# Two layer norms of a graph network by statistics instructions, with the rows written by ScalarE

## What was changed

The row means and variances come from one `bn_stats` instruction per node tile (49 per norm, 128x128 each), combined by a few small operations on DVE in three parts: chunks 0 to 2, 3 to 4 and 5 to 6. ScalarE takes the square roots and writes relu((x - mean) * inverse deviation) straight from X, one activation per node tile. In the second norm the statistics of a chunk follow its combining, and ScalarE's writing of parts 1 and 2 stands between its copies of the projected rows; the first four products of P use one pair of PSUM banks in turn, since the others are still in use by the combining. GpSimd's first memset of the sums (AGG) waits until DVE has made its constants.

```diff
@@ -89,6 +89,8 @@
     CP = len(QUADS) * NI
     Q_ORDER = [4, 5, 6, 0, 1, 2, 3]
     QB = 3
+    LN_PARTS = [(0, 3), (3, 5), (5, 7)]
+    ONE_BANK = QB + 1
     assert NI * NB == NT and ITER * SL == NG and NG % 4 == 0 and NT == ITER
     USES = (NG - DG) // RP
     assert DG + 2 * END + 2 * PAIRS * CS == NG and CITER % 2 == 0 and IT % HR == 0
@@ -204,6 +206,7 @@
         fine_iota, h = carve(q_space, h, HH, dt=I16)
 
         rows, a = carve(q_space, a, RP * GT, F)
+        tile_stats, _ = carve(q_space, a, NT, 6)
         onehot, a = carve(q_space, a, max(CD), GE)
         xs, a = carve(q_space, a, F)
         hs, a = carve(q_space, a, F)
@@ -332,9 +335,7 @@
             k.source, k.h_ready, k.stored = sem(f"{name}_source"), sem(f"{name}_h_ready"), sem(f"{name}_stored")
 
         ln_sems = Sems()
-        ln_sems.centred, ln_sems.squared = sem("ln_centred"), sem("ln_squared")
-        ln_sems.squares_used = sem("ln_squares_used")
-        ln_sems.var, ln_sems.root = sem("ln_var"), sem("ln_root")
+        ln_sems.var, ln_sems.root, ln_sems.scaled = sem("ln_var"), sem("ln_root"), sem("ln_scaled")
 
         in_idx, in_x, in_w = sem("in_idx"), ring("in_x", (NI + 1) // 2), sem("in_w")
         iota_done, consts = sem("iota_done"), sem("consts")
@@ -588,14 +589,14 @@
             j0, j1 = SUBS[c % len(SUBS)]
             return Q_ORDER[c // len(SUBS)] * NB + j0, j1 - j0
 
-        def halves(c, n):
-
-            b = 2 + 2 * (c % QB)
+        def halves(c, n, first=False):
+
+            b = 2 if first else 2 + 2 * (c % QB)
             return PS[:, b:b + 2, :].rearrange("p a b -> p (a b)")[:, 0:n * H2].rearrange("p (j f) -> p j f", f=H2)
 
         def p_bank(c):
             j0, j1 = QUADS[c % len(QUADS)]
-            return halves(c, j1 - j0)
+            return halves(c, j1 - j0, c < ONE_BANK)
 
         def q_bank(c):
             return halves(c, pq_tiles(c)[1])
@@ -801,6 +802,7 @@
             nc.gpsimd.memset(ones[:], 1.0)
             nc.gpsimd.memset(ones_bf[:], 1.0)
             nc.gpsimd.memset(zeros, 0.0)
+            pool.wait_ge(consts, 1)
             nc.gpsimd.memset(AGG, 0.0).then_inc(agg_zeroed, 1)
 
             def gather_all(table, row, freed, before, landed, first):
@@ -853,17 +855,24 @@
 
         @block.scalar
         def _(act):
-            def squares(turn):
-
-                for i in range(NI):
-                    act.wait_ge(ln_sems.centred, i + 1 + turn * NI)
-                    if i >= 2:
-                        act.wait_ge(ln_sems.squares_used, i - 1 + turn * NI)
-                    nc.scalar.activation(o_s[:, i % 2, :], node_tiles(H, i), ACT.Square).then_inc(ln_sems.squared, 1)
-                act.wait_ge(ln_sems.var, turn + 1)
-                nc.scalar.activation(stat[:, 3, :], stat[:, 2, :], ACT.Sqrt).then_inc(ln_sems.root, 1)
-
-            squares(0)
+            def deviations(turn, b):
+
+                t = slice(LN_PARTS[b][0] * NB, LN_PARTS[b][1] * NB)
+                act.wait_ge(ln_sems.var, turn * len(LN_PARTS) + b + 1)
+                nc.scalar.activation(stat[:, 3, t], stat[:, 2, t], ACT.Sqrt).then_inc(ln_sems.root, 1)
+
+            def normalize(turn, b, ready):
+
+                act.wait_ge(ln_sems.scaled, turn * len(LN_PARTS) + b + 1)
+                for i in range(*LN_PARTS[b]):
+                    for j in range(i * NB, (i + 1) * NB):
+                        ins = nc.scalar.activation(H[:, j, :], X[:, j, :], ACT.Relu, bias=stat[:, 5, j:j + 1],
+                                                   scale=stat[:, 4, j:j + 1])
+                    ins.then_inc(ready, 1)
+
+            for b in range(len(LN_PARTS)):
+                deviations(0, b)
+                normalize(0, b, ln.source)
 
             for c in range(2):
                 k, n = conv[c], node[c]
@@ -995,11 +1004,6 @@
                     for i in range(NI):
                         act.wait_ge(n.source, i + 1)
                         nc.scalar.activation(node_tiles(H, i), o_s[:, i % 2, :], ACT.Relu).then_inc(n.h_ready, 1)
-                else:
-                    squares(1)
-
-
-            act.wait_ge(sg.rows_zeroed, 16 * NT)
 
             def turned_h(i):
                 act.wait_ge(pq.turned, i + 1)
@@ -1009,16 +1013,30 @@
                 act.wait_ge(dn.rest[0], SPLIT + c + 1)
                 nc.scalar.copy(q_part(c, 1), q_rest(c)).then_inc(dn.part[1], 1)
 
+            def p_rows(i):
+                for c in range(i * len(QUADS), (i + 1) * len(QUADS)):
+                    j0, j1 = QUADS[c % len(QUADS)]
+                    act.wait_ge(pq.product, c + 1)
+                    if i >= 2 and j0 == 0:
+                        act.wait_ge(pq.p_stored[i % 2], 16 * (i // 2))
+                    nc.scalar.copy(p_s[:, i % 2, j0 * H2:j1 * H2].rearrange("p (j f) -> p j f", f=H2), p_bank(c)
+                                   ).then_inc(pq.p_ready, 1)
+
+            deviations(1, 0)
+            normalize(1, 0, node[1].h_ready)
+            deviations(1, 1)
+            act.wait_ge(sg.rows_zeroed, 16 * NT)
             turned_h(0)
-            for c in range(CP):
-                i, (j0, j1) = c // len(QUADS), QUADS[c % len(QUADS)]
-                if j0 == 0 and i + 1 < NI:
+            p_rows_after = {0: 1, 1: 2}
+            for i in range(NI):
+                if i + 1 < NI:
                     turned_h(i + 1)
-                act.wait_ge(pq.product, c + 1)
-                if i >= 2 and j0 == 0:
-                    act.wait_ge(pq.p_stored[i % 2], 16 * (i // 2))
-                nc.scalar.copy(p_s[:, i % 2, j0 * H2:j1 * H2].rearrange("p (j f) -> p j f", f=H2), p_bank(c)
-                               ).then_inc(pq.p_ready, 1)
+                p_rows(i)
+                if i in p_rows_after:
+                    b = p_rows_after[i]
+                    normalize(1, b, node[1].h_ready)
+                    if b + 1 < len(LN_PARTS):
+                        deviations(1, b + 1)
             for c in range(CH):
                 act.wait_ge(pq.product, CP + c + 1)
                 nc.scalar.copy(q_part(c, 0), q_bank(c)).then_inc(dn.part[0], 1)
@@ -1124,35 +1142,43 @@
                 step(v.tensor_scalar(tmp, tmp, -0.5, 1.5, ALU.mult, ALU.add))
                 step(v.tensor_tensor(inv, inv, tmp, ALU.mult))
 
-            def row_sum(i):
-                return v.tensor_reduce(stat[:, 0, i * NB:(i + 1) * NB], X[:, i * NB:(i + 1) * NB, :], AX.X, ALU.add)
-
-            def layer_norm(turn, out_ready):
-
-                step(v.tensor_scalar(stat[:, 1, :], stat[:, 0, :], -1.0 / F, None, ALU.mult))
-                for i in range(NI + 1):
-                    if i < NI:
-                        t = slice(i * NB, (i + 1) * NB)
-                        v.tensor_tensor(H[:, t, :], X[:, t, :], bc(stat[:, 1, t], F), ALU.add).then_inc(ln_sems.centred, 1)
-                    if i >= 1:
-                        dve.wait_ge(ln_sems.squared, i + turn * NI)
-                        v.tensor_reduce(stat[:, 0, (i - 1) * NB:i * NB], as_tiles(o_s[:, (i - 1) % 2, :]), AX.X, ALU.add
-                                        ).then_inc(ln_sems.squares_used, 1)
-                dve.wait_ge(ln_sems.squares_used, NI + turn * NI)
-                v.tensor_scalar(stat[:, 2, :], stat[:, 0, :], 1.0 / F, EPS, ALU.mult, ALU.add).then_inc(ln_sems.var, 1)
-                dve.wait_ge(ln_sems.root, turn + 1)
-                inverse_root(step, stat[:, 2, :], stat[:, 3, :], stat[:, 4, :], stat[:, 5, :])
-                for i in range(NI):
-                    t = slice(i * NB, (i + 1) * NB)
-                    v.scalar_tensor_tensor(H[:, t, :], H[:, t, :], 0.0, bc(stat[:, 4, t], F), ALU.max, ALU.mult
-                                           ).then_inc(out_ready, 1)
-                    yield i
-
-            for i in range(NI):
+            def variance(b):
+
+                t = slice(LN_PARTS[b][0] * NB, LN_PARTS[b][1] * NB)
+                even, odd = tile_stats[:, t, 1:3], tile_stats[:, t, 4:6]
+                v.tensor_tensor(stat[:, 0, t], even[:, :, 0], odd[:, :, 0], ALU.add)
+                v.tensor_tensor(stat[:, 1, t], even[:, :, 0], odd[:, :, 0], ALU.subtract)
+                step(v.tensor_tensor(stat[:, 2, t], even[:, :, 1], odd[:, :, 1], ALU.add))
+                step(v.scalar_tensor_tensor(stat[:, 1, t], stat[:, 1, t], F / 4.0, stat[:, 1, t], ALU.mult, ALU.mult))
+                step(v.tensor_tensor(stat[:, 2, t], stat[:, 2, t], stat[:, 1, t], ALU.add))
+                v.tensor_scalar(stat[:, 2, t], stat[:, 2, t], 1.0 / F, EPS, ALU.mult, ALU.add).then_inc(ln_sems.var, 1)
+
+            def scales(turn, b):
+
+                t = slice(LN_PARTS[b][0] * NB, LN_PARTS[b][1] * NB)
+                dve.wait_ge(ln_sems.root, turn * len(LN_PARTS) + b + 1)
+                inverse_root(step, stat[:, 2, t], stat[:, 3, t], stat[:, 4, t], stat[:, 1, t])
+                v.scalar_tensor_tensor(stat[:, 5, t], stat[:, 0, t], -0.5, stat[:, 4, t], ALU.mult, ALU.mult
```

(42 more changed lines are left out.)

## What the kernel has to compute

```python
def _layernorm(x, eps=1e-05):
    m = jnp.mean(x, axis=-1, keepdims=True)
    v = jnp.var(x, axis=-1, keepdims=True)
    return (x - m) / jnp.sqrt(v + eps)

def sage_conv(x, src, dst, W_nbr, W_root, b):
    summed = jax.ops.segment_sum(x[src], dst, num_segments=N)
    deg = jax.ops.segment_sum(jnp.ones(E), dst, num_segments=N)
    return summed / jnp.maximum(deg, 1.0) @ W_nbr + x @ W_root + b

h = jnp.maximum(_layernorm(x), 0.0)
h = jax.nn.relu(sage_conv(h, ..., W1_nbr, W1_root, b1))
x = x + sage_conv(h, ..., W2_nbr, W2_root, b2)

h = jnp.maximum(_layernorm(x), 0.0)
z = jnp.concatenate([h[src], h[dst], edge_attr], axis=1) @ W.T + b
z = batch_norm_over_edges(z) * gamma + beta
msg = jax.nn.sigmoid(z[:, :H]) * jax.nn.softplus(z[:, H:])
x = x + h + jnp.zeros_like(h).at[src].add(msg)
```

## The kernel as it stood

| | |
|---|---|
| time, median of 3 runs | 3729.04 us (3716.24 to 3729.49) |
| the profiled execution's own time | 3721.53 us |
| its span in the profile | 3719.7 us |
| GpSimd busy | 2562.9 us, 69% of the span |
| TensorE busy | 2494.7 us, 67% |
| DVE busy | 1852.1 us, 50% |
| ScalarE busy | 1390.6 us, 37% |
| mean granted TensorE clock | 0.826 |

### Profiler output for the unedited kernel

How to read it: one execution, slowest core, us unless ns; L and a number is a source line. 1 busy time by engine, 2 the same in 40 slices (tenths; PEclk the granted TensorE clock), 3 DMA queues, 4 the chain that set the end, 5 groups by cost and what they waited for, 6 DMA issues and landing times.

```text
span 3719.7 us, 63807 instructions
## 1 busy us (share of the span) xinstructions
PE 2494.7 (67%) x14630; PEld 1714.3 (46%) x14631; DVE 1852.1 (50%) x4037; ACT 1390.6 (37%) x2555; POOL 2562.9 (69%) x2545
## 2 busy tenths in 40 slices
PE   0889888688888876988888998942222114566348
PEld 0656666455565554544444444521111113555248
DVE  7756655555566657433333333334333225666348
ACT  3333322210100005222222222249877777777600
POOL 4777777577777732777777777737777777777730
PEclk9989988788889988999999999975555556787679
DMA  4322322354455533888888888876655556777358
GB/s 116 101 87 86 102 86 86 100 169 135 154 167 170 172 108 113 305 289 283 293 283 289 293 287 284 288 268 232 215 192 186 201 195 235 255 259 257 108 181 264
DMA packets 339781, 734.17 MB, mean 197 GB/s; under 512 B 68377, under 2 KB 132221, under 8 KB 335809
## 3 DMA queue, kind: packets, MB, share of 16 engines
q1 hardware_dynamic: 244049, 489.82, 38.1%
q0 software_dynamic: 93440, 218.82, 19.9%
q10 hardware_dynamic: 2160, 24.09, 1.7%
HBM read 457.27 MB, written 275.20 MB: 197 GB/s over the span
## 4 chain that ended last, share of the span: by engine, by line
POOL 48%; PE 18%; issue 17%; DVE 7%; DMA 5%; DVEq 2%; ACT 2%; POOLq 0%; SPq 0%; ACTq 0%
POOL m_tab L851 20%; POOL Q L819 10%; POOL H L819 9%; POOL arena L819 9%; PE PS L1638 4%; PE PS L1628 4%; PE PS L1821 3%; DMA m_tab<-Q,pos_i 2%; PE PS L1700 2%; DMA Q<-base_tab 1%; DVEq L1191 1%; PE PS L1766 1%; DVEq L429 1%; DVE Q L1211 0%; DVE Q L1208 0%
## 5 line engine op out<-in xcount | busy, mean ns | idle before, releaser
L819 POOL DMA_INDIRECT Q<-h_tab,src_i x960 | 957.0, 997 | 346.6 <-issue 289.6
L851 POOL DMA_INDIRECT m_tab<-Q,pos_i x784 | 838.3, 1069 | 275.3 <-issue 233.8
L1830 PE MATMUL PS<-ident,arena 128*128 128x128 f32 x784 | 196.5, 399 | 695.4 <-DVE arena L1522 611.9
L1638 PE MATMUL PS<-Q 128*128 x2668 | 432.5, 310 | 166.3 <-DVE arena L1183 87.9
L819 POOL DMA_INDIRECT H<-p_tab,src_i x400 | 383.0, 958 | 232.5 <-issue 120.0
L1037 ACT ACTIVATE arena<-PS,LB 128x512 f32<-128x512 f32 x392 | 248.4, 685 | 719.6 <-PE PS L1805 716.8
L1638 PEld LDWEIGHTS PS<-Q 128*128 128x128 f32 x2668 | 368.5, 213 | 251.4 <-issue 247.5
L1830 PEld LDWEIGHTS PS<-ident,arena 128*128 128x128 f32 x784 | 129.3, 201 | 755.6 <-issue 533.5
L819 POOL DMA_INDIRECT arena<-p_tab,src_i x384 | 365.4, 951 | 117.0 <-issue 115.8
L1805 PE MATMUL PS<-arena,WC 128*128 128x512 f32 x784 | 369.9, 594 | 0.0
L1800 PE MATMUL PS<-H,Q 128*128 x1464 | 357.4, 387 | 0.0
(11 more groups left out here) (242 smaller groups left out, 4164.2 us busy)
## 6 DMA issues: line engine op xcount, KB each, us to landing
z_tab<-arena SPq DMA_DIRECT2D x196, 512.0 KB
Q<-z_tab SPq DMA_DIRECT2D x196, 512.0 KB, 6.5
Q<-m_tab SPq DMA_DIRECT2D x234, 264.0 KB, 4.7
arena<-in_edge_t SPq DMA_DIRECT2D x196, 256.0 KB, 3.5
m_tab<-arena SPq DMA_DIRECT2D x48, 792.0 KB
m_tab<-src_i SPq DMA_DIRECT2D x112, 264.0 KB
arena<-dst_tab SPq DMA_DIRECT2D x196, 128.0 KB, 4.3
Q<-h_tab,src_i POOLq DMA_INDIRECT x960
```

Source lines behind the costliest of these rows:

```text
L819: nc.gpsimd.indirect_dma_start(row(s, k), None, table, bass.IndirectOffsetOnAxis(src_i[:, t:t + 1], 0)).then_inc(landed[s], 16)
L851: nc.gpsimd.indirect_dma_start(m_tab, bass.IndirectOffsetOnAxis(pos_i[:, t:t + 1], 0), mrow[:, s, k, :], None).then_inc(ms.scattered[s], 16)
L1638: ins = mm(pair_sums(m % k.banks, slice(0, F)), row(t), oh[:, t * P:(t + 1) * P], start=t == 0, stop=t == n_tiles - 1, skip_group_check=True)
L1830: ins = turn(PS[:, 2 + q, t * P:(t + 1) * P], msg_t[:, q, t * P:(t + 1) * P], ident[:])
```

## Expected

DVE's serial passes were taken to bound the kernel at both layer norms; 13 us at the start plus 12 us in the second norm made 25 us off 3729, near 3704. Predicted: 3703 us, range 3689 to 3718.

## Timing with the edit

The edit saved 0.51% of the run time.

The changed kernel takes 3704.78 us (median of six runs, 3698.14 to 3708.04). The kernel before, run beside it, takes 3723.22 us (six runs, 3715.33 to 3729.49). The ratio is 0.9949, with a 95% interval of 0.9931 to 0.9966: 0.3 to 0.7% faster, 18.4 us between the medians. The profiled execution took 3704.92 us, with a span of 3703.1 us against 3719.7.

The account below looks back on a forecast made before the run.

Parts of the forecast that it names:

- The two terms: The forecast's gains at the two layer norms: 13 us at the first and 12 us at the second, 25 us together.
- Start: First layer norm: last rows written near 30 us instead of 41.5, first gather near 36 instead of 49.5, 13 us less.
- the stretched cast: Before the first norm: DVE's cast, 6.12 us under GpSimd's memset, shrinks below 1 us, so statistics begin near 5 us.
- ScalarE's writing of the rows: Both norms: 49 short activations each on ScalarE, estimated at 0.25 to 0.3 us apiece at 128 columns.
- three small chains of 2.5 us: First norm: three small chains of about 2.5 us each, counted before the last rows are written near 30 us.
- the 5.6 us of the kernel before: End of the first norm: the first gather is released 5.6 us after the last store's issue.
- Second norm: Second layer norm and projections: first part ready near 1400 us, gather near 1446 instead of 1458, 12 us less.
- Combining with statistics: Second norm on DVE: combining a chunk together with its statistics costs about 3.8 us.
- The rival that ScalarE is in the way: Both norms: activations of 0.6 us or more, 29 us per norm, delay the projections; about 3745 us; chance of slower 0.03.
- the one term: The price of one row activation on ScalarE in both norms, forecast at 0.25 to 0.3 us.

## Looking back

### Why the prediction came out as it did

The main cause of the measured 0.5% is that DVE no longer makes three passes over all nodes (sums, centring, sums of squares) before the first rows of a norm can be written. In the first norm the first rows are written from 14.9 us instead of 34.5, in the second 17.0 us after the first combining instead of 40.2. Most of that lead is given back behind it: the kernel's first gather starts 8.3 us earlier (41.15 instead of 49.48 us), and the second norm with its projections is 4.3 us shorter (73.5 instead of 77.8 us). Of the 8.3 us, 3.3 are not DVE's passes but GpSimd's memset, moved behind DVE's constants: with the memset put back where it stood, the first gather started at 44.41 us. A kernel with the first norm changed and the second as before measured 0.9965 (0.9951 to 0.9979) of the kernel before, against 0.9949 (0.9931 to 0.9966) for the whole change. What limits the gain is ScalarE: its 49 activations per norm, each with a scale and a bias read per partition from memory, pace at 0.39 us and write rows for 19.2 us a norm.

- **The direction and the time were right, the time in part by luck.** 3703 us was forecast, between 3689 and 3718, and 3704.8 was measured. The forecast took 13 us at the start and 12 us in the second norm off 3729, the median of three runs. The two terms measured 8.3 and 4.3 us, 12.6 and not 25. The time came out near for two other reasons: six runs of the kernel before beside the changed one have their median at 3723.2, 6 us lower, and the medians differ by 18.4 us, 5.8 more than the two terms. In the two profiles the convolutions are 1.3 us and pass 1 is 2.8 us shorter after the change; nothing forecast that, and no run shows that it belongs to the change.
- **Start, 13 us forecast, 8.3 measured.** The mechanism was right: DVE's passes and the stretched cast go, and the arrival of X paces the first statistics. The term that was mis-sized is ScalarE's writing of the rows. It was put at 0.25 to 0.3 us an activation by reading a square root of 49 columns, 0.24 us, across to 128 columns; that one has neither a scale nor a bias from memory. The row activation takes 0.479 us, 0.39 in a train (21 in 8.18 us). At 0.275 us the 49 would have been 13.5 us instead of 19.2. Besides, the square root of a part waits on ScalarE behind the rows of the part before, which leaves two gaps of 1.5 us between the rows; the forecast has three small chains of 2.5 us and doesn't say which of them the rows hide. The last rows were written at 37.1 us, not at 30. A part of that came back: the first gather started 3.7 us after the last store's issue ended, where the forecast kept the 5.6 us of the kernel before.
- **Second norm, 12 us forecast, 4.3 measured.** Combining with statistics was sized well: 1.09 + 1.09 + 1.45 us a chunk, 3.6 with the overlaps, against 3.8. The first normalized rows came 23.2 us sooner after the first combining, and 18.9 us of that were given back. From there the rows, the evictions of the transposed H and the copies of P all run on ScalarE: the first part's rows hold it for 8.2 us, and later ones stand for 5.5 us twice between the copies of P. That ScalarE's rows would give back a part was forecast; the same mis-sized activation made the part too small. The forecast left out that the first products of P, on one pair of PSUM banks, wait for each other's copy: 4.1 us from the first copy to the second instead of 1.3, for two chunks.
- **The rival that ScalarE is in the way was the right kind, and too heavy.** It priced an activation at 0.6 us or more, for a time of 3745 us. At 0.39 us in a train the effect took half of the forecast gain and not all of it.

Two kernels show that the price of the row activation is what was missing. Both leave the mean and the deviation out of the rows and keep every wait. With 49 activations without a scale and bias from memory, one takes 0.293 us instead of 0.479 (21 in 4.29 us instead of 8.18): the first gather comes 9.1 us earlier still, at 32.1 us, and the second norm's stretch falls from 73.5 to 60.5 us. With one activation of 896 columns per chunk, 6.2 us a norm, the first gather starts at 31.1 us and the stretch is 61.6 us. Measured against the kernel before they came to 0.9896 (0.9871 to 0.9921) and 0.9868 (0.9843 to 0.9893). So the stages behind pass a gain on, and it was not lost there. An estimate on a straight line between 0.204 and 0.390 us a piece, the paces of the 49 activations without and with the operands, gives for the forecast's 0.275 us 13.9 us at the start and 12.3 us in the second norm: nearly the 13 and 12 that were forecast. So by this estimate the one term accounts for nearly all of the shortfall.

The Trainium skill's page "ScalarE: Activation LUTs", section "What ACT_TABLE_LOAD costs", gives 186 ns plus 0.833 ns a column and about 93 ns for each pointer operand, with about 93 ns of overlap between activations in a train. An estimate from these figures is 479 ns with two operands and 293 ns with none, and 386 and 200 ns a piece in a train. The traces agree: 479 and 293 ns, and 390 and 204 ns a piece.

Three things stay open. The convolutions between the two norms, whose work is the same in all these kernels, ranged from 1323 to 1338 us from profile to profile; what moves them is not known, and it keeps the whole times from splitting the gain more finely than the stretches do. What the one pair of PSUM banks costs by itself was not measured. Whether taking the square roots ahead of the earlier part's rows would give back the gaps of 1.5 us was not tried.

### What to carry to other kernels

Before moving a pass from one engine to another, price the new instruction by one of the same form in the trace, operands included: a per-partition scale and bias nearly doubled a 128-column activation here, from 0.204 to 0.390 us in a train. Then add up all that the receiving engine does in that stretch: DVE's work left the path, and 19.2 us of rows on ScalarE came onto it, in front of the evictions that TensorE waits for. Look also at the short instructions that other engines wait for: here ScalarE's square roots of 0.20 us stood behind trains of 8.18 and 5.49 us of rows, and in the first norm each left a gap of 1.5 us. To put them ahead of the train is the obvious next step, though no kernel here has tried it.

### What the runs showed of the hardware

- GpSimd's memset of 5.4 us held up a DVE cast of int32 to float for its whole length (6.12 us, ending 0.08 us after the memset, against 0.81 us with the memset moved, where it ends 0.08 us after a shorter memset of 0.53 us). DVE's statistics instructions ran beside the same memset unhindered: 14 in 2.81 us from 6.42 us, the memset lasting from 4.96 to 10.33 us; 21 in 4.15 us with the memset over, in the kernel that has it back where it stood. The Trainium skill's page "SBUF — State Buffer", section "SBUF: two separate sides", says that GpSimd and some forms of DVE instruction lock a shared pair of ports for a whole instruction, and that the other one blocks. The cast is in line with that: it started at 2.44 us beside a memset that was already running (2.35 to 2.54 us), and three more memsets followed without a gap. The statistics instruction is by these rows not among the forms that a memset stops.
- A statistics instruction of 128 columns takes 0.277 us, and 0.207 us in a train (7 in 1.45 us); at 512 columns it takes 0.684 us. A 128-column one thus costs 40% of one four times as long.
